# Routing shares of a mixture of experts: copied over the partitions by DMA instead of by products

## What was changed

A slot's shares are no longer spread by products. They are transposed once in f32 (`r3`, no bf16 pieces), copied by ScalarE into `routT` (12 partitions by 512) and written by a DMA that ScalarE issues to a scratch tensor in DRAM, `rout_out`. For each unit SyncE issues two DMAs that read two rows of it (4 KB) and write them to 64 partitions each, 512 KB a unit, into one of four buffers `shares`, in memory that the first stage used for `gathw`. VectorE multiplies from there. The cutting into pieces, the copies to threefold form and `r` go; `eb3` is f32 with 12 rows. The router's first product (`rh`) works on the two column halves of the array at once, 256 columns each, and its second (`lg`) needs two weight loads instead of four. On TensorE the first layer of a unit stands between the two halves of the second layer, and the tables of the small steps are new (they are cut here). ScalarE's first-layer activation moves behind the first of the second layer.

```diff
-ROUT = 2 * 3 * EXPERTS
+ROUT = 2 * EXPERTS
...
-        rhT = sb("rhT", [2 * RH, 2, COLS])
+        rhT = sb("rhT", [P, 2, COLS // 2])
...
-        rest = sb("rest", [P, GROUP, NE])
-        rout3 = sb("rout3", [P, GROUP * CHUNKS, 3 * EXPERTS], BF16)
-        thrice = xref[:, :, :, :].rearrange("p k n c -> p (k n c)")[:, 0:GROUP * PAIRS * 3 * ROUT // 2].bitcast(BF16).rearrange(
-            "p (j k e) -> p j k e", k=3, e=ROUT)
+        routT = xref[0:ROUT, :, :, :].rearrange("p k n c -> p (k n c)")[:, 0:GROUP * COLS].rearrange("p (k n) -> p k n", k=GROUP)
         spread = xrefw[:, 0:GROUP, :, :].rearrange("p k n c -> p k (n c)")
-        rout3T = ring[0:3 * ROUT, 2, 2 * COLS:2 * COLS + GROUP * COLS // 2].bitcast(BF16).rearrange("p (k n) -> p k n", k=GROUP)
+        shares = gathw[:, :, :, :].rearrange("p a (b x) n -> p (a b) x n", x=2)
+        rout_out = nc.dram_tensor("rout_out", (SLOTS, ROUT, COLS), F32, kind="Internal").ap()
...
-            for s in range(SLOTS):
+            def store(s):
                 sp.wait_ge(y_done, s + 1)
                 sp.dma_start(out[s], h_of(s)).then_inc(stored, 16)
+
+            for t in range(UNITS):
+                s, p = t // EPAIRS, t % EPAIRS
+                if p == 0:
+                    sp.wait_ge(rout_stored[s % GROUP], 16 * (s // GROUP + 1))
+                for x in range(2):
+                    after(sp, e2r_done[x], t - SHARES + 1)
+                for b in range(2):
+                    rows = slice(b * EXPERTS + 2 * p, b * EXPERTS + 2 * p + 2)
+                    sp.dma_start(shares[b * C:(b + 1) * C, t % SHARES, :, :],
+                                 rout_out[s, rows, :].unsqueeze(0).broadcast_to([C, 2, COLS])
+                                 ).then_inc(shares_in[t % SHARES], 16)
+                if p == EPAIRS - 1 and s > 0:
+                    store(s - 1)
+            store(SLOTS - 1)
             sp.wait_ge(stored, 16 * SLOTS)
...
                 elif name == "rh":
                     pe.wait_ge(u2_done, n)
-                    last = pe.matmul(dst[0:2 * RH, :], par("rw1"), q_of(s), start=True, stop=True)
+                    for b in range(2):
+                        last = pe.matmul(dst[half[b], 0:COLS // 2], par("rw1"),
+                                         q_of(s)[:, b * (COLS // 2):(b + 1) * (COLS // 2)], start=True, stop=True)
                 elif name == "lg":
                     pe.wait_ge(cread("rh"), n)
-                    for j in range(PAIRS):
-                        last = pe.matmul(dst[:, j * 12:(j + 1) * 12], rhT[:, s % 2, j * 128:(j + 1) * 128],
-                                         par("rw2", 2 * RH), start=True, stop=True)
+                    for j in range(PAIRS // 2):
+                        last = pe.matmul(dst[:, j * 24:(j + 1) * 24], rhT[:, s % 2, j * 128:(j + 1) * 128],
+                                         par("rw2"), start=True, stop=True)
                 elif name == "r3":
                     b = BATCH_OF[s]
-                    pe.wait_ge(thrice_done, b + 1)
+                    pe.wait_ge(rout_done, b + 1)
                     for j in range(PAIRS):
-                        last = pe.transpose(dst[:, :].bitcast(BF16)[0:3 * ROUT, j * 128:(j + 1) * 128],
-                                            thrice[:, (s - BATCH[b][0]) * PAIRS + j, :, :].rearrange("p k e -> p (k e)"),
-                                            ident_b[:, :])
+                        last = pe.transpose(dst[0:ROUT, j * 128:(j + 1) * 128],
+                                            rout[:, s - BATCH[b][0], j * ROUT:(j + 1) * ROUT], ident)
                 last.then_inc(cmade(name), 1)
...
-            def r(t, x):
-                s, p = t // EPAIRS, t % EPAIRS
-                e = 2 * p + x
-                pe.wait_ge(cread("r3"), s + 1)
-                if x == 0:
-                    after(pe, e2r_done[1], t)
-                else:
-                    pe.wait_ge(e2r_done[0], t + 1)
-                pe.matmul(r_bank[:, :], sel_b[:, e * P:(e + 1) * P], rout3T[0:ROUT, s % GROUP, :],
-                          start=True, stop=True).then_inc(r_made[x], 1)
-
             def eb3(s):
                 after(pe, y_done, s)
-                pe.matmul(y_bank[:, :], eb3_b[:, :], rout3T[:, s % GROUP, :], start=True, stop=False,
+                pe.wait_ge(cread("r3"), s + 1)
+                pe.matmul(y_bank[:, :], par("eb3", ROUT), routT[:, s % GROUP, :], start=True, stop=False,
...
                           skip_group_check=True).then_inc(sem("eb3_made"), 1)
...
             c1_part(-1, 0)
             for t in range(ROUNDS):
-                if t < UNITS:
-                    l1(t)
                 c1_part(t, 0)
-                if 3 <= t < UNITS + 3:
-                    r(t - 3, 0)
                 if t >= 4 and (t - 4) % EPAIRS == 0:
                     eb3((t - 4) // EPAIRS)
                 if t >= 4:
                     l3(t - 4, 0)
                 if 1 <= t <= UNITS:
                     l2(t - 1, 1)
+                if t < UNITS:
+                    l1(t)
+                if 1 <= t <= UNITS:
                     l2(t - 1, 0)
                 if t >= 4:
                     l3(t - 4, 1)
                 c1_part(t, 1)
-                if 3 <= t < UNITS + 3:
-                    r(t - 3, 1)
                 c1_part(t, 2)
...
                 if name == "rt":
                     act.wait_ge(cmade("r3"), n)
-                    after(act, r_made[1], EPAIRS * (n - GROUP))
+                    after(act, rout_stored[s % GROUP], 16 * (s // GROUP))
                     after(act, sem("eb3_made"), n - GROUP)
-                    copy(rout3T[:, s % GROUP, :], cbank[("r3", s)][:, :].bitcast(BF16)[0:3 * ROUT, 0:COLS]
-                         ).then_inc(cread("r3"), 1)
+                    copy(routT[:, s % GROUP, :], cbank[("r3", s)][0:ROUT, :]).then_inc(cread("r3"), 1)
+                    act.wait_ge(cread("r3"), n)
+                    act.dma_start(rout_out[s], routT[:, s % GROUP, :]).then_inc(rout_stored[s % GROUP], 16)
...
-                if name == "rp":
-                    act.wait_ge(rout_done, b + 1)
-                    after(act, cmade("r3"), BATCH[b][0])
-                    copy(thrice[:, 0:w * PAIRS, :, :],
-                         rout3[:, 0:w * CHUNKS, :].rearrange("p (j a) e -> p j (a e)", a=2).unsqueeze(2).broadcast_to(
-                             [P, w * PAIRS, 3, ROUT])).then_inc(thrice_done, 1)
...
             c1_part(-1, 0)
             for t in range(ROUNDS):
-                if t < UNITS:
-                    act.wait_ge(l1_made, t + 1)
-                    for x in range(2):
-                        after(act, l2_made[x], t - 1)
-                    act.activation(e1[:, t % 2, :], e1_bank[:, :], ACT.Relu,
-                                   bias=par("eb1")[:, t % EPAIRS:t % EPAIRS + 1]).then_inc(e1_done, 1)
                 c1_part(t, 0)
                 for x in (1, 0):
                     if 1 <= t <= UNITS:
@@ -530,22 +508,16 @@
                         after(act, e2r_done[x], u - 2)
                         act.activation(e2[:, u % 3, x, :], e2_bank[x][:, :], ACT.Relu,
                                        bias=par("eb2")[:, e:e + 1]).then_inc(e2_done[x], 1)
+                    if x == 1 and t < UNITS:
+                        act.wait_ge(l1_made, t + 1)
+                        for y in range(2):
+                            after(act, l2_made[y], t - 1)
+                        act.activation(e1[:, t % 2, :], e1_bank[:, :], ACT.Relu,
+                                       bias=par("eb1")[:, t % EPAIRS:t % EPAIRS + 1]).then_inc(e1_done, 1)
                     c1_part(t, 2 - x)
...
-            step(dve.tensor_copy(ident_b[:, :], par("ident")))
-            step(dve.tensor_copy(sel_b[:, :], par("sel", ROUT)))
-
-            piece = par("piece", 3 * ROUT)
-            link(dve.tensor_copy(eb3_p[:, :], par("eb3", 3 * ROUT)))
-            step(dve.tensor_scalar(eb3_s[:, :], eb3_p[:, :], piece[:, 0:1], None, ALU.mult))
-            link(dve.tensor_tensor(eb3_r[:, :], par("eb3", 3 * ROUT), eb3_p[:, :], ALU.subtract))
-            link(dve.tensor_copy(eb3_p[:, :], eb3_r[:, :]))
-            step(dve.scalar_tensor_tensor(eb3_s[:, :], eb3_p[:, :], piece[:, 1:2], eb3_s[:, :], ALU.mult, ALU.add))
-            link(dve.tensor_tensor(eb3_r[:, :], eb3_r[:, :], eb3_p[:, :], ALU.subtract))
-            link(dve.tensor_copy(eb3_p[:, :], eb3_r[:, :]))
-            step(dve.scalar_tensor_tensor(eb3_b[:, :], eb3_p[:, :], piece[:, 2:3], eb3_s[:, :], ALU.mult, ALU.add))
...
-                    link(dve.tensor_tensor(flat(rout), flat(hot[:, 0, :, :]), flat(hot[:, 1, :, :]), ALU.add))
-
-                    part = lambda i: rout3[:, 0:w * CHUNKS, i * EXPERTS:(i + 1) * EXPERTS]
-                    after(dve, thrice_done, b)
-                    link(dve.tensor_copy(part(0), v3(rout)))
-                    link(dve.tensor_tensor(v3(rest), v3(rout), part(0), ALU.subtract))
```

(116 more changed lines are left out.)

## The program it belongs to

```python
E, TOP_K = 6, 2
rh = relu(features @ router_w1 + router_b1)                  # 64 -> 32
expert_logits = softmax(rh @ router_w2 + router_b2)          # 32 -> 6
top_w, top_i = top_k(expert_logits, TOP_K)
routing_weights = softmax(top_w)
h1 = relu(einsum('bsd,edh->bseh', features, expert_w1) + expert_b1)
h2 = relu(einsum('bseh,ehf->bsef', h1, expert_w2) + expert_b2)
expert_out = einsum('bsef,efo->bseo', h2, expert_w3) + expert_b3
sel = take_along_axis(expert_out, top_i[:, :, :, None], axis=2)
return sum(sel * routing_weights[..., None], axis=2)
```

## The kernel as it stood

| what | value |
|---|---|
| time, median of 3 runs | 916.36 us (914.44 to 921.27) |
| the profiled execution, its own time | 917.15 us |
| its span in the trace | 915.3 us |
| last stage | 726.7 to 912.9 us |
| 730 to 750 us: PE, DVE, ACT busy of 20 us; granted clock | 17.34, 17.21, 13.27; 0.87 |
| 770 to 790 us: the same | 20.00, 16.27, 14.90; 1.00 |
| 790 to 810 us | 20.00, 13.67, 10.91; 1.00 |
| 810 to 830 us | 20.00, 14.96, 15.04; 1.00 |
| 870 to 890 us | 19.32, 7.83, 13.53; 1.00 |
| 890 to 916 us, of 26 us | 18.09, 7.02, 3.93; 0.73 |
| GpSimd in all of these | 0 |
| DMA share of 16 engines, 790 us to the end | 4 to 8% |

### Its profile

One profiled execution on the slowest core, in us unless ns is written; L12 is line 12 of the kernel. 1 busy time (PEld: TensorE's weight loads), 2 busy tenths in 40 slices (PEclk: granted clock), 3 DMA queues, 4 the chain that ended last, 5 costly groups with the idle time before them and its releaser, 6 DMA issues. The chain is left out here.

```text
span 915.3 us, 12378 instructions
## 1 busy us (share of the span) xinstructions
PE 683.0 (75%) x3930; PEld 497.7 (54%) x3930; DVE 688.4 (75%) x1507; ACT 325.7 (36%) x832; POOL 503.0 (55%) x526
## 2 busy tenths in 40 slices
PE   3276867768685677767767765776788899999996
PEld 2274667547565655756665564665666533444331
DVE  6587977787787878788787868887796788775632
ACT  1143224123322422332242224223223368755660
POOL 4577777777777777777777777777750000000000
PEclk9998786997889879787878988898789989999997
DMA  6243343334334333433443343333320000000000
GB/s 231 68 151 104 104 149 103 103 103 149 106 100 139 115 106 101 151 103 103 115 137 106 100 149 107 102 101 103 107 71 1 0 1 1 12 13 24 13 24 23
DMA packets 27943, 82.40 MB, mean 90 GB/s; under 512 B 8816, under 2 KB 8896, under 8 KB 26640
## 3 DMA queue, kind: packets, MB, share of 16 engines
q0 software_dynamic: 24896, 67.35, 24.4%
q1 hardware_dynamic: 3024, 14.77, 4.4%
HBM read 79.72 MB, written 2.36 MB: 90 GB/s over the span
## 5 line engine op out<-in xcount | busy, mean ns | idle before, releaser
L719 POOL DMA_INDIRECT gath<-x_pairs,row x512 | 493.2, 963 | 164.2 <-issue 155.6
L897 PE MATMUL b_smp<-w_early,gathw 128*128 128x128 f32 x1024 | 176.0, 344 | 156.0 <-DVE gathw L1386 156.0
L897 PEld LDWEIGHTS b_smp<-w_early,gathw 128*128 128x128 f32 x1024 | 157.5, 180 | 187.3 <-DVE gathw L1386 143.6
L1386 DVE TENSOR_TENSOR gathw<-gath,b_w 128x2048 f32<-128x2048 f32 x64 | 146.3, 2286 | 116.5 <-DMA gath<-x_pairs,row 116.0
L908 PE MATMUL b_kv<-w_early,smpT 128*128 128x128 f32 x512 | 112.7, 305 | 34.2 <-DVE h_all L1297 24.6
L951 ACT ACTIVATE smpT<-b_smp 128x512 f32<-128x512 f32 x64 | 38.1, 596 | 277.3 <-PE b_smp L897 277.3
L908 PEld LDWEIGHTS b_kv<-w_early,smpT 128*128 128x128 f32 x512 | 86.6, 212 | 50.4 <-ACT smpT L951 49.3
L679 DVE TENSOR_TENSOR gath<-gath,b_w 128x512 f32<-128x512 f32 x54 | 37.0, 686 | 45.1 <-PE b_w L419 34.2
L1291 DVE TENSOR_REDUCE ho<-av 128x64 f32<-128x512 f32 x66 | 64.8, 982 | 0.0
L436 PE MATMUL b_aux<-gath,w_late 64*64 64x512 f32 x216 | 61.7, 649 | 1.1 <-DVE gath L679 0.9
L909 PE MATMUL b_v<-w_early,smpT 128*128 128x128 f32 x256 | 56.0, 305 | 0.0
(11 more groups left out here) (320 smaller groups left out, 1237.5 us busy)
## 6 DMA issues: line engine op xcount, KB each, us to landing
xref<-x_ref SPq DMA_DIRECT2D x9, 1024.0 KB, 4.9
gath<-x_pairs,row POOLq DMA_INDIRECT x512, 2.7
tokens_out<-h_all SPq DMA_DIRECT2D x9, 256.0 KB, 2.0
w_late<-late SPq DMA_DIRECT2D x1, 2277.0 KB, 11.1
w_early<-early SPq DMA_DIRECT2D x1, 616.0 KB, 3.5
txt_cat<-txt_table,txt_row POOLq DMA_INDIRECT x5, 2.7
txt_cat<-type_table,txt_i POOLq DMA_INDIRECT x5, 3.2
txt_i<-txt_idx SPq DMA_DIRECT2D x1, 5.0 KB, 6.0
```

The lines of the kernel that those rows point to most:

```text
L719: pool.indirect_dma_start(dst, None, table, bass.IndirectOffsetOnAxis(ap=index.bitcast(U32), axis=0), engine_sem=index_used).then_inc(done ...
L897: last = pe.matmul(b_smp[:, j * 128:(j + 1) * 128], gathw[:, c % 2, k, j * 128:(j + 1) * 128], ident, is_transpose=True, start=(k == 0), s ...
L1386: dve.tensor_tensor(gathw[:, c % 2, :, :].rearrange("p k (n c) -> p n k c", n=POINTS), gath[:, c % RING, :, :].rearrange("p n (k c) -> p n ...
```

## A guess before measuring

TensorE was taken to bound the last stage from about 750 us on. Savings on spreading products and router, less the f32 bias product's cost, gave net 25 us; 5 to 6 us came off that, giving 897 us, range 884 to 910.

## On the chip

Run time went down by 1.3%.

The changed kernel takes 907.25 us (median of 5 runs, 903.81 to 909.10), the kernel before 916.36 us (914.44 to 921.27). The medians lie 9.1 us apart, 1.0%; the ratio as estimated from the single runs is 0.9874, 1.3% less, with a 95% interval of 0.9841 to 0.9908. The profiled execution of after is its fastest one (903.81 us, span 901.9), so its trace shows 13.4 us less than the trace of before, more than the medians do.

The account below looks back on a forecast made before the run.

Parts of the forecast that it names:

- TensorE bounds the last stage: Last stage, from about 750 us on: TensorE is the limit, busy 20 of 20 us from 770 to 830 us.
- Spreading products, 0.76 us a unit, 20.5 us in all: Last stage, TensorE: removing them saves 0.32, 0.37 and 0.07 us of issue a unit, 20.5 us over 27 units.
- The bias product in f32, 4.5 us: Last stage, TensorE: f32 costs some 0.5 us more a slot, 4.5 us in all, judged from the first layer's 0.86 us.
- 3.0 us for a unit: Last stage, TensorE: a unit needs 3.77 us less 0.76, so 3.0 us.
- The router, 9.1 us saved: Last stage, TensorE: both router products halve, saving about 4.5 us on the first and 4.6 us on the second.
- Other engines take 5 to 6 us of the room: Last stage: waits for VectorE and ScalarE, and the unshrunk dependent start until 750 us, take off 5 to 6 us.
- The transfers, hidden: Last stage: a unit's 512 KB takes about 2.5 us, below TensorE's 3.0 us, hidden by four buffers; near in last nine units.
- The way to a slower kernel that I named: Last stage: repeated-row reads at 0.4 rate, 5.9 us a unit, give 925 us; chance 0.07 for slower by over 1%.
- The end: End of the last stage: it gains because product and multiplication no longer take turns; no size given.

## Review

### Why the prediction was right in direction and range, and 10 us too low

I forecast 897 us, 884 to 910, and faster by over 1% with a chance of 0.82. The kernel took 907.25 us against 916.36, 9.1 us less; the ratio estimated from the runs is 0.9874, 1.3% faster. The main cause is the one named: TensorE bounds the last stage, and the 54 products that spread the routing shares left it. The kernel before with nothing but these products and their waits taken out took 895.84 us, 20.4 us less. The change brought only 9.1 us because what it put in their place costs TensorE time again, above all the bias product in f32.

- **Spreading products, 0.76 us a unit, 20.5 us in all: the number came, but with luck.** Taking them out alone gave 20.4 us. I had added up pieces of the chain that ended last, 0.32, 0.37 and 0.07 us. But the product of the first piece ran beside the first layer, which had started 0.01 us after it (877.23 and 877.24). Without these products a unit took 3.21 us instead of 3.77, so 0.56 us less, and TensorE's time at full clock fell by 16.8 us. In the traces the rest is 2.9 us less lost to the clock and 1.3 us ahead of the stage, which I hadn't counted.
- **The bias product in f32, 4.5 us: the term that was mis-sized.** I judged it from the first layer's 0.86 us, a piece of the same chain; from its own start to the next product's, with nothing beside it, the first layer takes 1.05 us. The bias product takes 1.05 us too, not 0.86, and the bf16 one before took 0.32: 0.73 us times nine slots, 6.6 us, where I had put 0.5 us each. With this product cut to one bf16 pass the changed kernel took 897.59 us instead of 907.25, 9.7 us less. The Trainium skill, in FP8 and Floating Point Precision, section TensorE Precision Notes, states that true FP32 takes 4 passes through the array. The traces agree in kind: 3.3 times from start to start here.
- **The new order of a unit: not priced at all.** I took 3.0 us for a unit, 3.77 less the spreading products; it was 3.48 us. With the first layer between the halves of layer two, layer three's last product meets its next one in the same bank, and layers two and three took 67.9 us of full-clock time instead of 63.3. With the first layer back ahead of the block they took 65.1 us, a unit 3.21 us and the kernel 904.11 us, 3.1 us less, by intervals that overlap. So the order explains 2.8 of these 4.6 us; the other 1.8 us stay open. The Trainium skill, in TensorEngine Tiling (Array Packing), section Key Properties, states that a change of the tiling mode drains the array. The rows fit that, at 0.1 us: in the kernel before, the first layer (64 by 128) held TensorE 0.96 us with a spreading product (36 by 128) behind it and nothing beside it (873.49 to 874.45), and in the changed kernel 1.05 us with 64 by 64 products behind. No run isolates it.
- **The router, 9.1 us saved: 6.0 us came.** Its two products fell from 16.9 to 10.9 us. The f32 transposes of the shares took 1.6 us more than the bf16 ones, which I hadn't named.
- **Other engines take 5 to 6 us of the room: wrong reason.** TensorE was busy 19.1 to 20.0 of 20 us in every window from 750 to 850 us. The room was never there: its own time fell by 12.1 us in the traces, not 25. The 5 to 6 us that I took off stood for other waits and made up, by luck, for part of what I had missed.
- **The transfers, hidden: right, for a reason I didn't see.** With all of them left out the changed kernel took 905.73 us, 1.5 us less, within the spread. But with the old lists of small steps (and the first layer ahead) it took 924.73 us, and VectorE waited 20.9 us for the transfers. New lists that transpose the shares of two slots two or three rounds earlier are part of the price of a transfer, and I had passed over them. The way to a slower kernel that I named, reads slowed to 5.9 us a unit (6.1 us by the row that I took the rate from, 1,024 KB in 4.9 us), didn't come: units of 3.48 us ran with the transfers on.
- **The end: right, without a number.** From the last first layer's start to the last addition it took 23.8 us before (889.07 to 912.90) and 17.3 us after (882.13 to 899.45), as product and multiplication no longer take turns. With nothing but the spreading products and their waits left out of the kernel before it took 18.0 us, which bears this out.

Whether the single savings add isn't known: the one-pass bias product and the first layer back ahead of the block would together suggest about 894 us, an estimate from 907.25 less 9.7 and 3.1, and no run did both.

### What to carry to other kernels

Price a product that changes type by the distance from its start to the next start, alone. A piece of the chain that ended last is not such a price where two products run side by side: count how many records and how many side-by-side products a row holds before taking it as a measure. When work leaves the engine that bounds a stage, list what the replacement puts back on that same engine; here 13 of the 25 us that left TensorE came back, 6.6 us of them through nine bias products, 2.8 through an order and 1.6 through a few transposes. A transfer can replace a product for nothing if the schedule starts it early enough, here some 6.4 us, and not otherwise.

### What the runs showed of the hardware

- The granted clock eats or gives several microseconds of a stage of 169 to 215 us: 7.3 us lost at the least (spreading products left out), 20.7 us at the most (the new order in the kernel before). It does so without a change on TensorE, too: the changed kernel lost 8.7 us, and with its transfers left out, by the same list of products (165.5 us at full clock, against 166.3), 14.5 us. The changed kernel with the first layer back ahead of the block needed 3.2 us less TensorE time and lost 3.4 us more to the clock, within that spread. Its lowest stretch before the end, 760 to 770 us at 0.78, has TensorE at 8.60 of 10 us busy, against 9.11 and 0.92 in the changed kernel; the last microseconds, where TensorE has little but layer three's products left, run at 0.50, the lower level (1.2 GHz), in the traces of before and after.
- Reads that repeat the same 4 KB over 64 partitions, 256 KB each, land after 5.0 us when six are issued within 3.6 us, while a store of 256 KB lands after 2.1 us. From the issue of the write of a slot's shares to VectorE's release by the first of them it is 6.4 us. Timeline of after, the write's issue and the release:

```profile
818.30 0.30 ACTq L485 DMA_DIRECT2D rout_out<-xref  x1
...
824.71 1.30 DVE L655 TENSOR_TENSOR gath<-gath,gathw 128x512 f32<-128x512 f32 x2 [1.84 <-DMA gathw<-rout_out]
```

- In the ten microseconds from 820 us the queues moved 225 GB/s at 0.89 of their time, and TensorE stayed busy 9.76 us of them. Window of after:

```profile
820.00:830.00 10.00, 9.76 (x64) 3.29 (x66) 4.07 (x7) 6.28 (x10) 0.00 (x0) 1.00 0.89 225
```
